# Channel attention's last batches: another order for centring, squares, logarithms and products by the roots

## The diff under test

VectorE's centring goes from the middle of the even unit to its end. ScalarE's squares go from ahead of the rounding of the queries to behind the last shares. In the last unit, VectorE's products by the roots of the first five batches go ahead of the copy of a variance, and ScalarE rounds the output ahead of the logarithms.

```diff
                     exponentials(n + 1, 3)
-                    if normalised_in(b) is not None:
-                        squares(normalised_in(b))
                     round_queries(n + 2)
                     make_shares(n + 1, 2)
...
                     round_keys(n + 2)
                     make_shares(n + 1, 3)
+                    if normalised_in(b) is not None:
+                        squares(normalised_in(b))
...
+                    round_output(n)
                     if n == UNITS - 1:
                         logarithms(BATCH - 1)
-                    round_output(n)
...
                     tops(n + 1, 3)
-                    centre(normalised_in(b))
                     invert(n + 1, 2)
...
                     take_rest(n + 1, 3)
+                    centre(normalised_in(b))
...
                     take_rest(n + 1, 3)
+                    if n == UNITS - 1:
+                        for k in range(EARLY):
+                            normalise(k)
                     keep_variance(normalised_in(b - 1))
                     if b > 0 and (b - 1) % BATCH == 0:
                         split_wo((b - 1) // BATCH)
-                    if n == UNITS - 1:
-                        for k in range(EARLY):
-                            normalise(k)
                     split_output(n)
```

## What the kernel has to compute

```python
w_heads = concatenate(chunks, axis=2)         # projections of z1ss and u1ss
q, k, v = split(w_heads, 3, axis=1)
score = einsum('bndi,bndj->bnij', q + r_w_bias, k) * SCALE
prob = softmax(score, axis=-1)
attn_vec = einsum('bnij,bndj->bndi', prob, v)
x = einsum('od,bdl->bol', Wo, attn_vec) + bo + z1ss
m = mean(x, axis=1, keepdims=True)
var = var(x, axis=1, keepdims=True)
return (x - m) * rsqrt(var + LN_EPS)
```

## The kernel as it stood

| what | us |
|---|---|
| median of 3 runs (3512.24 to 3520.11) | 3517.34 |
| the profiled execution's own time | 3520.36 |
| its span in the trace | 3518.6 |
| time from one batch to the next, in the last eight | 38.9 |
| centring of one batch, VectorE | 1.27 |
| squares of one batch, ScalarE | 1.06 |
| products by the roots of five batches, VectorE, at 1447.04 and 1451.58 | 4.62 and 1.22 |
| rounding of the output, ScalarE, at 1449.74 | 0.57 |
| VectorE's wait for the last early variance, up to 1446.43 | 6.38 |

### Profiler output for the unedited kernel

How to read it: one execution, slowest core, us unless ns; L and a number is a source line. 1 busy time by engine, 2 the same in 40 slices (tenths; PEclk the granted TensorE clock), 3 DMA queues, 4 the chain that set the end, 5 groups by cost and what they waited for, 6 DMA issues and landing times. The chain is left out here.

```text
span 3518.6 us, 64821 instructions
## 1 busy us (share of the span) xinstructions
PE 3266.7 (93%) x25550; PEld 2595.7 (74%) x25550; DVE 2541.7 (72%) x3255; ACT 1984.5 (56%) x4517; POOL 1518.4 (43%) x944
## 2 busy tenths in 40 slices
PE   8989999999999999789999998899988899999978
PEld 6868888888888888578877886799975555565534
DVE  2468888878888888577778777655536777787776
ACT  2147777777777777466777676555532333333312
POOL 2212222222222222046656666455545566776753
PEclk9989999999999999899999999899998999999988
DMA  3357676766776655500021111200040000000000
GB/s 127 124 159 153 144 149 144 167 150 144 151 168 145 132 134 131 174 16 32 31 77 57 43 43 52 94 25 25 19 140 10 13 19 19 1 19 19 13 18 13
DMA packets 628904, 289.81 MB, mean 82 GB/s; under 512 B 548865, under 2 KB 567297, under 8 KB 628609
## 3 DMA queue, kind: packets, MB, share of 16 engines
q1 hardware_dynamic: 626432, 281.58, 31.6%
q10 hardware_dynamic: 2176, 4.19, 0.3%
HBM read 126.34 MB, written 25.17 MB: 43 GB/s over the span
## 5 line engine op out<-in xcount | busy, mean ns | idle before, releaser
L1502 POOL TENSOR_TENSOR tok_pr<-tok_pr,tok_ma 128x1024 f32<-128x1024 f32 x128 | 305.8, 2414 | 266.6 <-DVE tok_pr L1887 266.6
L2867 POOL TENSOR_TENSOR rec_rs<-rec_sE,rec_rT 128x1024 f32<-128x1024 f32 x128 | 316.6, 2474 | 232.3 <-DVE rec_sE L3378 183.6
L863 ACT ACTIVATE l_pr<-l_ps_s,l_top 128x512 f32<-128x512 f32 x512 | 348.0, 691 | 100.8 <-DVE l_top L1047 99.5
L1063 DVE SCALAR_TENSOR_TENSOR l_share<-l_pr,l_inv,l_share 128x512 f16<-128x512 f32 x512 | 364.7, 754 | 15.2 <-ACT l_share L873 15.2
L873 ACT ACTIVATE l_share<-l_pr,l_inv 128x512 f16<-128x512 f32 x512 | 342.0, 721 | 54.9 <-DVE l_inv L1055 37.0
L1047 DVE TENSOR_REDUCE l_top<-l_ps_s 128x2 f32<-128x1024 f32 x256 | 306.1, 1216 | 54.6 <-PE l_ps_s L668 54.6
L684 PE MATMUL l_ps_c<-l_shareT,l_v 128*64 128x256 f16 x5120 | 306.9, 275 | 5.4 <-DVE l_o_lo L1093 5.4
L684 PEld LDWEIGHTS l_ps_c<-l_shareT,l_v 128*64 128x64 bf16 x5120 | 272.0, 110 | 39.6 <-issue 30.9
L3378 DVE TENSOR_TENSOR_SCAN rec_sE<-rec_wE,rec_ps_v 128x1024 f32<-128x1024 f32 x128 | 292.6, 2286 | 4.4
L1000 POOL CAST l_v<-l_v_rest 128x512 bf16<-128x512 f32 x64 | 39.0, 610 | 580.5 <-DVE l_v_rest L1071 580.5
L1762 ACT ACTIVATE tok_pr<-tok_pr,tok_shift 128x256 f32<-128x256 f32 x512 | 254.6, 500 | 11.6 <-DVE tok_shift L1895 10.9
(11 more groups left out here) (530 smaller groups left out, 9787.3 us busy)
## 6 DMA issues: line engine op xcount, KB each, us to landing
ahead_piece<-x SPq DMA_DIRECT2D x32, 512.0 KB, 4.3
ahead_piece<-in_c SPq DMA_DIRECT2D x32, 512.0 KB, 5.0
ahead_rows<-x SPq DMA_DIRECT2D x21, 512.0 KB, 3.7
x<-tok_xb SPq DMA_DIRECT2D x16, 512.0 KB, 2.8
ahead_piece<-in_L_w_qk SPq DMA_DIRECT2D x14, 512.0 KB, 6.2
l_xt<-in_xT SPq DMA_DIRECT2D x8, 512.0 KB, 6.0
l_ct<-in_cT SPq DMA_DIRECT2D x8, 512.0 KB, 6.9
l_xn<-in_x SPq DMA_DIRECT2D x8, 512.0 KB, 4.6
```

The lines of the kernel that those rows point to most:

```text
L863: act.activation(pr[slot(n, t)][:, h, :], ps_s[:, t % 2, h, :], ACT.Exp, bias=top[:, t, h:h + 1], accum_out=mass[:, t, h:h + 1]).then_inc( ...
L1063: dve.scalar_tensor_tensor(out=share[slot(n, t)][:, h, 1, :], in0=pr[slot(n, t)][:, h, :], scalar=inv[:, t, h:h + 1], in1=share[slot(n, t) ...
L1502: pool.tensor_tensor(tile, tile, ma[u][:, :, :].rearrange("p t k -> p (t k)").unsqueeze(1).to_broadcast([P, 2, TT * TOK]), ALU.add).then_i ...
L2867: pool.tensor_tensor(rs[j % 2][:, :, :], sE[j % 2][:, :, :], rT[s][:, :, :], ALU.mult).then_inc(rs_made, 1)
```

## A guess before measuring

TensorE was taken to bound the touched stretch, busy 38.85 of 38.90 us per batch. Terms 8 + 2.5 + 0.9 - 3.3 - 1 gave about +7 us, hence 3524.5 us, range 3516 to 3532.

## Measured

Change in run time: +0.22%.

The kernel after takes 3523.5 us (median of 9 runs, 3520.04 to 3527.34) against 3516.53 us before (9 runs, 3512.17 to 3520.11), a ratio of 1.0022 with a 95% interval of 1.0013 to 1.0031: slower, by 7.0 us of the medians. Its profiled execution took 3527.11 us, with a span of 3525.3 us.

The account below looks back on a forecast made before the run.

Parts of the forecast that it names:

- The wait: In five ordinary batches, the value projection starts about 1.6 us late, waiting for the centring's read of ps_d: +8 us.
- The alternative that VectorE would finish early enough to hide the centring: In the batches, value projection loses almost nothing; only the gain at the end stays, 3513 us; no separate chance given.
- The clock: Behind the new waits, half-speed matmuls would add to the sum; no size given.
- The sum: Over the whole change, 8 + 2.5 + 0.9 - 3.3 - 1, about +7 us.
- The sixth batch and the last pair: Squares ahead of logarithms and roots in the sixth batch, about +2.5 us; ahead of the output's rounding, about +0.9.
- The end: In the last unit, the remainder starts near 1449.4, -3.3 us; output projection may keep full clock, another 1 to 2.

## Looking back

### Why the prediction came out nearly right, and which of its terms were off

**The main cause.** TensorE was busy in 38.85 of the 38.90 us of each batch, so a wait of its own is paid in full. The value projection of the next batch writes bank ps_d, which the centring reads; with the centring at the end of the unit, TensorE waited 1.73 to 1.82 us for it in six batches, 10.5 us in all, where it had not waited before. With the centring alone put back the kernel took 3510.88 us, 7.1 us less than the kernel before timed beside it (3517.98); with only centring and squares moved it took 3532.18 us, 14.2 us more. With the centring one pair of remainders (1.41 us) earlier, the waits were 0.39 us each and the kernel took 3516.03 us. The Trainium skill advises, in "Perfetto Trace Analysis", section "Optimizing Tensor Performance", that independent groups of matmuls rotate through different PSUM banks, so that ScalarE's or VectorE's reading of one overlaps the next group. The trace agrees from the other side: the mean and the next projection share the bank ps_d, and with its reader placed last TensorE waited 1.73 us.

**The wait.** Forecast as 1.6 us per batch, from the durations of the instructions that would stand ahead of the centring. It measured 1.73 to 1.82; 0.15 us of that lies between the centring's end and the projection's start, which the sum left out. The size came out near in part by luck. The forecast had the last remainder end 0.3 us behind the point at which TensorE was ready, where it had ended 2.2 us behind it before; the 1.27 us of the centring, which it gave as the reason, would have left it 0.9 us behind. The remainder ended 0.4 behind, because the squares' move took another 1.1 us out of VectorE's list, which the forecast did not name: of two kernels that differ in the squares' place alone, one has an instruction of 1.25 us in VectorE's list and the other the same one in 0.15. The alternative that VectorE would finish early enough to hide the centring came only in part: VectorE did finish earlier, but then its last remainders waited for the keys, which TensorE makes (0.15 us idle at 1239.92).

**The clock: the term that was mis-sized.** The sum put nothing on a lower clock behind the new waits, and named it only as a possible addition. Behind the third wait the value projection fell from 0.12 to 0.21 us between matmuls, and that batch took 42.16 us instead of 40.7: 1.5 us. It came in the one trace of each of the two kernels that have waits of this length, and in none of the four with a shorter wait or none, the kernel before among them. Why the third wait and no other was followed by it stays open.

**The sixth batch and the last pair.** In the sixth batch ScalarE has the squares and then the logarithms and roots of five batches ahead of what TensorE needs; in the last pair of units it has the squares ahead of the output's rounding. The forecast put 2.5 us on the first (its wait for the centring included) and 0.9 on the second. In the sixth batch TensorE's wait behind the roots grew from 4.48 to 5.38 us, beside the 1.73 of the centring, 2.6 in all; in the last pair its wait for the output's remainder grew from 5.43 to 6.44, 1.0 us.

**The end.** Forecast as -3.3 us for the rounding ahead of the logarithms and -1 for the clock. From the last unit's first product to the last output projection the kernel gained 3.8 us, 3.3 of them in TensorE's wait for the output's remainder (4.75 to 1.44 us). The output projection ran at full clock after a wait of 1.44 us, 0.23 us between matmuls, where it had 0.43 after one of 4.75 us; but the last variance's four matmuls took 3.27 us instead of 1.96, so that 1.1 us stayed.

**The sum.** Forecast +7, and the total moved by 7.0 us, with an interval of 4.6 to 10.9 by the ratio, which leaves open whether it is over 0.2% (7.0 us). The touched stretch itself grew by 9.5 us in one pair of profiles: 8.7 for the five ordinary waits, 1.5 for the clock behind one of them, 2.6 for the sixth batch, 1.0 for the last pair and -4.9 for the end. The remaining 0.6 us is matmul time behind the roots at a granted clock of 0.91 against 0.95; the kernel with only the end's new order had it as well, so it is not shown to be the new waits'. What the forecast lacked is above all the clock (1.5) and 0.7 us of the five waits, against 0.6 us more gain at the end. That the total met the forecast so closely is chance: in six traces the blocks behind, with the same instructions throughout, took from 2041.5 to 2046.0 us, the two with which the change was compared differ by 2.9 us there, and the interval holds 9.5 as well as 7.

### What to carry to other kernels

Before an instruction is moved back in an engine's list, look for who else waits for its output or for the buffer that it frees: on an engine that is nearly always busy, a wait of 1.7 us six times cost more than the whole end of the stage gave back. An instruction with slack (the products by the roots, the logarithms) is well placed behind one that the busiest engine waits for, and in a wait that its own engine has anyway. Where several moves come in one change, time them apart: here the two at the end gained 4.9 us from the last unit to the next block, and one line, the centring's, cost 14.5 us of the touched stretch (324.6 against 310.0 us without it).

### What the runs showed of the hardware that was not expected

One of six waits of nearly the same length (1.73 to 2.00 us), each time the third, was followed at once by matmuls at the lower of TensorE's two clock levels (1285.55 us: 0.21 us apart instead of 0.12), in both kernels that had such waits, and the other five were not. A VectorE instruction on two elements per partition was busy for 1.25 us or for 0.15, by the place of ScalarE's squares alone; no trace says what held it up. And the time of unchanged blocks varied by 4.5 us from trace to trace of these six kernels, more than some of the differences looked for; reading the touched stretch alone, in one trace of each kernel, separated the end's new order (310.9 against 315.0 us) where the medians could not.
